# Another order of work for the first two graphs of a hypergraph network

### What does this kernel compute?

```python
def hypergraph_conv(x, adj, W, b):
    H = (adj != 0).astype(x.dtype)
    w = adj.reshape(N, -1)[:, :C]            # first row of adj: edge weights
    xw = jnp.einsum('ncd,hd->nch', x, W)
    Dn = jnp.einsum('nce,ne->nc', H, w)
    Dn = jnp.where(Dn > 0, 1.0 / Dn, 0.0)
    Be = H.sum(axis=1)
    Be = jnp.where(Be > 0, 1.0 / Be, 0.0)
    m = Be[:, :, None] * jnp.einsum('nce,nch->neh', H, xw)
    out = Dn[:, :, None] * jnp.einsum('nce,neh->nch', H, m)
    return out + b

h = jax.nn.relu(hypergraph_conv(x, adj, W1, b1))     # 256 -> 512
h = layer_norm(h, gamma, beta)
y = hypergraph_conv(h, adj, W2, b2)                  # 512 -> 256
return _layernorm(x + (y + x))
```

### Which lines change?

The load of graph 2's adjacency is issued ahead of those of beta and b2. In slot 0, VectorE takes graph 2's incidence behind both evictions, and graph 2's edge chain (guard, reciprocal, split) ahead of y; ScalarE takes graph 2's `ht` ahead of the copy of beta's row, and the doubling of graph 1's x moves from slot 0 to slot 1; GpSimd takes the low half of graph 2's `hb` ahead of y's low halves, in slot 0 in place of slot 1.

```diff
             load_x(0, 1)
+            sp.wait_ge(h_done, 1)
+            load_adj(1, 0)
+            sp.dma_start(beta_all[:, :], rows(beta)).then_inc(s_beta, 16)
             sp.dma_start(b2_all[:, :], rows(b2)).then_inc(s_b2, 16)
-            sp.dma_start(beta_all[:, :], rows(beta)).then_inc(s_beta, 16)
 
             def slot(m, j):
-                if known(m, j + 2):
+                if known(m, j + 2) and number(m, j) != -2:
                     wait(sp, ht_tile, tiles(m, j, 1))
                     wait(sp, h_done, ones_(m, j + 2))
                     load_adj(m, j + 4)
-                    if number(m, j) not in (-2, -1):
+                    if number(m, j) != -1:
                         turn_h(m, j + 2)
...
# VectorE
                 if known(m, j):
                     conv1_out(m, j, 0)
-                if known(m, j + 2):
+                if known(m, j + 2) and i != 0:
                     incidence(m, j + 2)
                 if known(m, j):
                     conv1_out(m, j, 1)
-                    if i != 0:
+                    if i == 0:
+                        incidence(m, j + 2)
+                    else:
                         stats1(m, j, 0)
                         stats1(m, j, 1)
...
                     node_recip(m, j + 1)
+                if i == 0:
+                    edge_guard(m, j + 2)
+                    edge_recip(m, j + 2)
+                    edge_split(m, j + 2)
                 if known(m, j):
                     project_out(m, j, 0)
...
                     project_out(m, j, 1)
-                if i == 0:
-                    edge_guard(m, j + 2)
-                    edge_recip(m, j + 2)
-                    edge_split(m, j + 2)
...
# ScalarE
                     a_high(m, j + 1, 1)
+                if i == 1:
+                    double(m, j)
                 if i == 0:
                     w2_high()
...
                     deviations(m, j)
-                if i == 0:
-                    beta_row_out()
                 if known(m, j + 2):
                     incidence(m, j + 2, 0)
                     incidence(m, j + 2, 1)
+                if i == 0:
+                    beta_row_out()
...
                     x_high(m, j + 2)
-                if known(m, j + 1):
+                if known(m, j + 1) and i != 0:
                     double(m, j + 1)
...
# GpSimd
+                if known(m, j + 1) and i not in (0, 1):
+                    hb_low(m, j + 1)
                 if known(m, j + 1) and i != 0:
-                    hb_low(m, j + 1)
                     x_low(m, j + 1)
...
+                if i == 0:
+                    hb_low(m, j + 2)
                 if known(m, j):
                     y_low(m, j, 0)
```

### What does the profiler show before the change?

How to read it: one execution, slowest core, us unless ns; L and a number is a source line. 1 busy time by engine, 2 the same in 40 slices (tenths; PEclk the granted TensorE clock), 3 DMA queues, 4 the chain that set the end, 5 groups by cost and what they waited for, 6 DMA issues and landing times.

```text
span 344.5 us, 10536 instructions
## 1 busy us (share of the span) xinstructions
PE 334.2 (97%) x2865; PEld 330.6 (96%) x2865; DVE 324.8 (94%) x1089; ACT 250.1 (73%) x596; POOL 207.3 (60%) x257
## 2 busy tenths in 40 slices
PE   7899999999999999999999999999999999999992
PEld 6799999999999999999999999999999999999982
DVE  3889999999999999999999999999999999999885
ACT  5678667787767777776777777677877767787644
POOL 2446677555577755557765556776555677655420
PEclk9999999999999999999999999999999999999997
DMA  7622232223333232233322223332332333221002
GB/s 225 220 49 79 76 110 98 73 76 80 103 107 107 76 92 76 77 106 107 106 65 93 86 76 107 107 106 68 78 97 77 107 107 98 70 50 44 30 33 91
DMA packets 31726, 31.27 MB, mean 91 GB/s; under 512 B 17984, under 2 KB 18912, under 8 KB 31712
## 3 DMA queue, kind: packets, MB, share of 16 engines
q1 hardware_dynamic: 31568, 30.98, 30.1%
q10 hardware_dynamic: 144, 0.13, 0.1%
HBM read 18.78 MB, written 8.39 MB: 79 GB/s over the span
## 4 chain that ended last, share of the span: by engine, by line
PE 92%; DMA 3%; DVE 2%; SPq 2%; issue 1%; ACT 0%; DVEq 0%
PE ys L474 17%; PE zr L444 16%; PE ps L403 9%; PE ys L479 8%; PE zr L453 8%; PE qs L491 8%; PE zr L462 8%; PE ps L408 4%; PE aps L388 4%; PE aps L390 4%; PE qs L496 4%; DMA adj_in<-in_adj_dram 3%; DVE v L677 0%; SPq L310 0%; DVE r_lo L763 0%
## 5 line engine op out<-in xcount | busy, mean ns | idle before, releaser
L1245 POOL TENSOR_TENSOR hb_hi<-ht,edge_inv 128x512 fp32r<-128x512 f32 x30 | 31.6, 1055 | 105.4 <-DVE edge_inv L900 100.8
L1103 ACT ACTIVATE r<-v 128x512 f32<-128x512 f32 x64 | 40.4, 632 | 42.8 <-DVE v L677 42.8
L444 PE MATMUL zr<-w_hi,p_hi 128*128 128x256 f32 x256 | 64.7, 277 | 0.0
L444 PE MATMUL zr<-w_lo,p_hi 128*128 128x256 f32 x256 | 64.5, 276 | 0.0
L474 PE MATMUL ys<-w_hi,r_hi 128*128 128x256 f32 x256 | 61.4, 277 | 0.6 <-ACT r_hi L1108 0.5
L474 PE MATMUL ys<-w_lo,r_hi 128*128 128x256 f32 x256 | 61.2, 276 | 0.0
L1238 POOL TENSOR_TENSOR y_lo<-y,y_hi 128x256 fp32r<-128x256 f32 x63 | 46.6, 757 | 15.5 <-ACT y_hi L1097 15.4
L677 DVE SCALAR_TENSOR_TENSOR v<-zr,node_inv,b_all 128x512 f32<-128x512 f32 x64 | 47.7, 745 | 3.2 <-PE zr L453 1.3
L453 PE MATMUL zr<-w_hi,p_lo 128*128 128x256 f32 x256 | 50.2, 277 | 0.0
L1274 POOL TENSOR_TENSOR x_lo<-x_in,x_hi 128x512 fp32r<-128x512 f32 x32 | 46.8, 1462 | 5.2 <-DVE hb_lo L639 5.2
L474 PEld LDWEIGHTS ys<-w_hi,r_hi 128*128 128x128 f32 x256 | 48.2, 188 | 1.0 <-issue 1.0
(11 more groups left out here) (131 smaller groups left out, 989.7 us busy)
## 6 DMA issues: line engine op xcount, KB each, us to landing
adj_in<-in_adj_dram SPq DMA_DIRECT2D x32, 256.0 KB, 2.8
x_in<-in_x_dram SPq DMA_DIRECT2D x32, 256.0 KB, 2.6
out_dram<-out_sb SPq DMA_DIRECT2D x31, 256.0 KB, 2.0
w_in<-in_L_gnn_W_dram SPq DMA_DIRECT2D x2, 512.0 KB, 5.7
h_cols<-h SPq DMA_TRANSPOSE x30, 2.9
gamma_all<-in_L_gnn_gamma_dram SPq DMA_DIRECT2D x1, 256.0 KB, 5.3
b_all<-in_L_gnn_b_dram SPq DMA_DIRECT2D x1, 256.0 KB, 6.8
beta_all<-in_L_gnn_beta_dram SPq DMA_DIRECT2D x1, 256.0 KB, 8.9
```

The costliest lines, as they stand in the source:

```text
L444: pe.matmul(z_ps[t][:, cols], p_hi[:, k, at], w[:, k, cols], start=(k == 0 and w is w1_hi), stop=False)
L1103: act.activation(r[:, t, :], v[:, t, :], ACT.Relu).then_inc(r_tile, 1)
```

### How long did it take before?

| what | value |
|---|---|
| median of 3 runs | 346.93 us (346.65 to 346.95) |
| the profiled execution | 346.35 us, its span 344.5 us |
| TensorE matmuls busy | 334.2 us (97%) |
| VectorE busy | 324.8 us (94%) |
| ScalarE, GpSimd busy | 250.1 us (73%), 207.3 us (60%) |
| chain that ended last | TensorE 92%, DMA 3%, VectorE 2% |
| DMA in the first two of 40 slices | 225 and 220 GB/s; mean of the span 91 GB/s |

### What was predicted before the run?

The prediction took TensorE, busy 97% of the span, as the bound. Gains of 1.2 us in graph 0 and 0.2 to 0.3 us in graph 1, less 0.1 us, summed to 1.4 us: 345.5 us, range 344.7 to 346.5.

### What happened to the run time?

Change in run time: +0.96%.

The changed kernel takes 349.69 us (median of 6 runs, 349.03 to 350.9); the kernel before, in the same runs, 346.94 us (346.13 to 347.29). The ratio is 1.0096, with a 95% interval of 1.0079 to 1.0114. The forecast was 345.5 us.

What follows compares the result with a forecast made beforehand.

Steps and rivals of the forecast that it cites:

- TensorE's waits in graph 0: Graph 0: waits at r's transposes (0.76 us), the first projection (0.24 us) and the second transposes (about 0.2 us) go; gain 1.2 us.
- The step into the build of A for graph 2: In graph 1, this build waits a little for hb's low half; readier operands should give 0.2 to 0.3 us.
- the term for graph 1: In graph 1, an earlier edge chain and hb's low half give 0.2 to 0.3 us, less 0.1 us for the doubling.
- the price of the doubling: Graph 1: doubling x (0.63 us) ahead of ScalarE's casts of r, where TensorE has some slack, counted as minus 0.1 us.
- the case for a slower kernel: Doubling delays r's casts and second projection by 0.63 us, early gain lost waiting for y or beta: 347.6 us; slower 0.07.

### Why was the prediction wrong?

**The gain that was forecast came, and more of it.** The prediction said that evicting the hidden layer's two halves in one go, with graph 2's adjacency loaded sooner, would end TensorE's waits in graph 0 and give 1.2 us. In the traces TensorE's transposes of r begin at 16.33 us in place of 17.29 us, without a wait, and graph 1's hidden layer at 21.72 us in place of 23.31 us, 1.6 us sooner. How much of this an execution shows varies: with the doubling alone moved in the kernel before, which leaves the work up to here as it was, a trace has graph 2's adjacency 0.5 us sooner, no such wait, and the hidden layer at 22.00 us. For graph 1 it counted 0.2 to 0.3 us from readier operands, less 0.1 us for the later doubling. From there to graph 1's projection TensorE needed 7.52 us in place of 8.43 us, a gain of 0.9 us. The step into the build of A for graph 2, which it had named, fell from 0.40 to 0.22 us (from the start of the matmuls just ahead to that of the build). More of the gain lay in two gaps that it did not count: some 0.36 us between the start of graph 1's transposes of r and that of the next aggregation, and 0.26 us in that aggregation's pair for A's low half. So the term for graph 1 was too small and only in part for the reason given. With the doubling left in slot 0, the change took 344.11 us where the kernel before took 346.74 us; no run took the rest of the change apart.

**The step that failed was the price of the doubling.** The prediction charged 0.1 us for moving the doubling of graph 1's x to slot 1, since it is 0.63 us of ScalarE at a place where TensorE has slack, and even the case for a slower kernel asked only for those 0.63 us once more (347.6 us). Measured, the move costs some 5.4 us: with it the change is 2.75 us slower than the kernel before, without it 2.63 us faster, each against the kernel before in its own set of runs. The charge was about right for the path that the prediction followed, through ScalarE's casts of r: TensorE's last matmuls of graph 1's projection start at 31.52 us with the doubling late and at 31.50 us with it early. The prediction looked at the engine that does the doubling and not at who else waits for it. SyncE waits for it before it loads graph 3's x, and the turning (the transpose by DMA) of graph 3's h stands behind that load in SyncE's order. Moved to slot 1, the doubling ran at 27.42 us although the casts and evictions around it had become 1.6 to 3.1 us earlier. The turning of an h that was done at 25.22 us went out at 29.00 us, 2.4 us later than with the doubling early (26.57 us); ScalarE, in order, waited 4.08 us for it with the cast of p (the aggregation that the hidden layer reads) behind, and TensorE waited 2.58 us.

**That the late doubling holds SyncE's queue is the main cause, and it was shown in three ways.** With the doubling put back in slot 0 and the rest of the change kept, the kernel took 344.11 us against 349.69 us. With the doubling alone moved in the kernel before, it went from 346.74 us to 351.29 us. With the doubling late but SyncE's turning issued ahead of the load that waits for it, the kernel took 344.41 us: the doubling's place on ScalarE then costs nothing measurable.

**The second part of the bill was TensorE's clock.** After the idle stretch TensorE ran from about 37 to 40 us at a granted clock of 0.50 (1.2 GHz). With 20 transposes of the identity filling most of the gap, the granted clock stayed at 1.00 and the work from graph 2's hidden layer to its aggregation of y took 13.64 us in place of 15.18 us. The kernel as a whole took 348.85 us in place of 349.69 us, less of a fall than those 1.54 us and not clear of the spread; in the trace with the transposes the wait ahead was 0.35 us longer. The Trainium skill, in "TensorE: Matmul & The Clock Gate", Part 1 (the HAM clock gate), says that a gate passes only some of the clock's pulses, according to how busy TensorE has lately been, half of them when it was idle; these traces agree, with 0.50 after the gap and 1.00 without it.

**The account.** Compared with the kernel that has the doubling in slot 0, the change starts graph 2's hidden layer 34.72 - 31.95 = 2.77 us later and reaches graph 2's aggregation of y 49.90 - 44.88 = 5.02 us later. Of the 2.25 us in between, 1.54 us is the half clock; the other 0.71 us is what came late behind the gap, a wait of 0.37 us for p's low half among it. The spans differ by 347.2 - 342.1 = 5.1 us, so the whole loss has been made by then.

**What stays open.** In the three traces with the doubling late and the turning behind it, the turning of graph 3's h took 4.3, 5.0 and 4.7 us to land; in the traces of before, of the doubling put back and of the turning issued first it took 3.0, 3.2 and 2.9 us. So, as an estimate, some 1.3 us of the changed kernel's wait is slow landing, in a transfer that TensorE did not wait for before. Slow landing and late issue came together in every trace, so no run shows what the late issue would cost with a landing of 3 us, nor whether the one brings about the other. Graph 5's adjacency, issued just ahead of it, was slow in the same traces (4.2, 4.9, 4.6 us). Why the DMA was slower there stays open.

### What carries over to other kernels?

Before an instruction is moved, follow its semaphore and not its duration: list every engine and queue that waits for it, and what stands behind that wait in their order. A DMA queue in program order is the place to look at first, since one held load can hold a transfer that the critical engine needs, as it did here for 3.8 us. And an early gain makes the schedule tighter: whatever does not move forward with the rest becomes the next wait, and where it idles TensorE, a half clock behind the gap can add to the bill: here 1.54 us on top of a gap of 2.58 us.

### What did the runs show of the hardware that was not expected?

- The half clock need not follow the gap at once. In the changed kernel TensorE idled from about 32.1 to 34.7 us, worked with 1.00 until about 36.7 us, and only then had 0.50, until about 40.1 us, while it was fully busy. In the kernel before with the doubling late, it idled from about 33.3 to 36.5 us; there the granted clock was 0.80 from 36.0 to 36.5 us and 0.50 from then until about 39.7 us, so TensorE came back to it.
- An idle stretch of 0.79 us, left by the 20 added transposes, brought no fall.
- The incidence of graph 2 (a VectorE instruction) took 1.22 us in the trace of before and 0.43 us, on the same operands, in the kernel before with the doubling late, where the adjacency also came sooner (14.87 in place of 15.36 us) and the transposes of r began at 16.32 us without a wait. TensorE's wait of 0.76 us for the late eviction, in the trace of before, is thus not in every execution, though the gain of the change with the doubling left in slot 0 was clear of the spread (344.11 us, 343.95 to 344.5, against 346.21 to 347.4).
